# Turning rows by products with the identity in place of TensorE's transpose mode

## The edit

Two of the three places that used TensorE's transpose mode now issue an ordinary matmul with the rows as the stationary operand and the identity as the moving operand: the turning of the normalized rows and of the outputs `y` (single precision), and that of the rotated rows (half precision). The turning of the second normalized rows (`turn_near`, `turn_far`) stays as it was. As a product writes single precision, a bank holds one group of 392 columns of rotated rows where it held two of half precision; so there are twelve groups, with twelve copies by ScalarE, in place of six.

```diff
 LN1T, QK, VV, YT, PROJ, X2T, QKT, ROUTE, TOK = (
-    (0, 1), (2, 3, 4, 5), (6, 9), (7, 8), (10, 11), (13, 14), tuple(range(15, 21)), (22,), (12, 21))
+    (0, 1), (2, 3, 4, 5), (6, 9), (7, 8), (10, 11), (13, 14), tuple(range(15, 27)), (28,), (12, 27))

+def turned_by_product(nc, out, x, ident):
+
+    return nc.tensor.matmul(out, x, ident, start=True, stop=True)

-def halfwords(bank):
-
-    return bank[:].bitcast(F16)

                     pos = QKT[g]
                     act.wait_ge(full[pos % NB], fills(kind, u, pos))
-                    nc.scalar.copy(qk_t[prev][:, 2 * g * UT:(2 * g + 2) * UT].rearrange("p (g t) -> p g t", g=2),
-                                   halfwords(bank[pos % NB])[:, 0:2 * UT].rearrange("p (g t) -> p g t", g=2))\
-                      .then_inc(free[pos % NB], 1)
+                    nc.scalar.copy(qk_t[prev][:, g * UT:(g + 1) * UT], bank[pos % NB][:, 0:UT]).then_inc(free[pos % NB], 1)

                     if n == 10 and has_next:
-                        for g in range(6):
+                        for g in range(NH):
                             copy_out_qk(g)

                         for t, (at, rows) in enumerate(zip(TILE_AT, TILE_ROWS)):
-                            last = nc.tensor.transpose(out[0:KD, at:at + rows], src[0:rows, t, k * KD:(k + 1) * KD],
-                                                       ident[0:rows, 0:rows])
+                            last = turned_by_product(nc, out[0:KD, at:at + rows], src[0:rows, t, k * KD:(k + 1) * KD],
+                                                     ident[0:rows, 0:rows])

                 def transpose_qk(g):

                     pos = QKT[g]
-                    out = halfwords(room(pos))
-                    for i in range(2):
-                        for t, (to, rows) in enumerate(zip(TILE_AT, TILE_ROWS)):
-                            at = (2 * g + i) * 2 * QW
-                            src = qk[0:rows, t].rearrange("p a x -> p (a x)")[:, at:at + 2 * QW]
-                            last = nc.tensor.transpose(out[:, i * UT + to:i * UT + to + rows], src,
-                                                       ident16[0:rows, 0:rows])
+                    out = room(pos)
+                    for t, (to, rows) in enumerate(zip(TILE_AT, TILE_ROWS)):
+                        src = qk[0:rows, t].rearrange("p a x -> p (a x)")[:, g * 2 * QW:(g + 1) * 2 * QW]
+                        last = turned_by_product(nc, out[:, to:to + rows], src, ident16[0:rows, 0:rows])
                     last.then_inc(full[pos % NB], 1)

                     if n == 10 and has_next:
                         pe.wait_ge(roped, 4 * u + 8)
-                        for g in range(6):
+                        for g in range(NH):
                             transpose_qk(g)
```

## What the kernel has to compute

```python
h = patches @ W + b                                  # (64, 196, 192)
n = layernorm(h)
q, k, v = heads(n @ Wq.T), heads(n @ Wk.T), heads(n @ Wv.T)   # 12 heads of 16
q, k = apply_rope(q), apply_rope(k)
scores = einsum('bhsd,bhtd->bhst', q, k) / sqrt(16)
weights = where(causal_mask, erf(scores) + 1.0, 0.0)
y = einsum('bhst,bhtd->bhsd', weights, v) / maximum(weights.sum(-1), 1e-6)
h = h + y @ Wproj.T
h = h + ffn(layernorm(h))                            # 8 experts, 2 for each token, and a shared one
```

## Where the time went without the edit

| what | value |
|---|---|
| median of three runs | 3803.32 us (3801.85 to 3807.51) |
| the profiled execution's own time | 3803.78 us |
| its span in the trace | 3802.0 us |
| TensorE (PE) busy over the span | 3494.7 us, 92% |
| VectorE / ScalarE / GpSimd busy | 65% / 45% / 37% |
| PE busy from 1000 to 1500 us (attention) | 474.78 of 500 us |
| granted TensorE clock in that stretch | 0.80 |
| granted TensorE clock from 2400 to 3800 us (experts) | 0.99 |

### Its profile

The page is one execution under the profiler, slowest core; times in us unless marked ns, Lnnn a source line. Parts: engine busy times, 40 slices in busy tenths (PEclk is TensorE's granted clock), DMA queues, the critical chain, the costliest instruction groups (busy, mean ns, idle before and its releaser), DMA issues. The chain is left out here.

```text
span 3802.0 us, 80213 instructions
## 1 busy us (share of the span) xinstructions
PE 3494.7 (92%) x28468; PEld 2502.6 (66%) x28468; DVE 2470.2 (65%) x4827; ACT 1713.6 (45%) x3390; POOL 1419.4 (37%) x1302
## 2 busy tenths in 40 slices
PE   6999999999999999999437999989999999999997
PEld 5777777777777777777323666666666666666665
DVE  5787888888888788888665555554544444454443
ACT  3454555455455455545103444444444444454443
POOL 0222222222222222222124555035556555555555
PEclk8787788788787788887558999999999999999999
DMA  2111111111111111110102222223232323223222
GB/s 82 40 40 40 53 40 46 47 40 47 45 52 40 40 47 46 42 38 27 61 0 77 70 70 70 67 60 64 37 64 40 59 44 59 60 37 64 40 39 31
DMA packets 166703, 186.18 MB, mean 49 GB/s; under 512 B 45263, under 2 KB 145711, under 8 KB 162319
## 3 DMA queue, kind: packets, MB, share of 16 engines
q1 hardware_dynamic: 95696, 123.03, 10.0%
q0 software_dynamic: 57472, 48.46, 8.6%
q10 hardware_dynamic: 13262, 10.65, 0.8%
HBM read 107.75 MB, written 67.85 MB: 46 GB/s over the span
## 5 line engine op out<-in xcount | busy, mean ns | idle before, releaser
L1261 DVE SCALAR_TENSOR_TENSOR ffn_hidden<-ffn_up,ffn_silu 128x490 f32<-128x490 f32 (+2 forms) x534 | 358.2, 672 | 807.5 <-ACT ffn_silu L1244 710.5
L674 POOL TENSOR_TENSOR weights<-weights,x_pair 128x400 f32<-128x400 f32 x384 | 395.5, 1030 | 908.4 <-DVE weights L538 704.6
L1244 ACT ACTIVATE ffn_silu<-ffn_gate 128x490 f32<-128x490 f32 (+2 forms) x534 | 311.0, 582 | 677.6 <-PE ffn_up L1212 656.6
L590 DVE RECIPROCAL recip<-x_product 128x200 f32<-128x200 f32 x384 | 534.6, 1392 | 0.0
L1229 PE MATMUL ffn_out<-ffn_w_hi,ffn_hidden_hi 128*126 128x192 f16 (+2 forms) x2124 | 522.5, 246 | 0.0
L1231 PE MATMUL ffn_out<-ffn_w_hi,ffn_hidden_lo 128*126 128x192 f16 (+2 forms) x2124 | 522.4, 246 | 0.0
L1230 PE MATMUL ffn_out<-ffn_w_lo,ffn_hidden_hi 128*126 128x192 f16 (+2 forms) x2124 | 522.3, 246 | 0.0
L1417 POOL DMA_INDIRECT out_rows<-done,kept x256 | 417.0, 1629 | 166.1 <-issue 95.4
L1407 POOL DMA_INDIRECT tokens<-dram_x,ids x256 | 280.0, 1094 | 389.5 <-issue 255.3
L725 PE MATMUL bank<-w_qkv,normed_t 96*128 96x192 f32 (+1 forms) x1024 | 375.2, 527 | 19.0 <-ACT normed_t L379 19.0
L745 PE MATMUL bank<-w_tok,patches 128*128 128x192 f32 x1536 | 345.3, 390 | 16.8 <-DVE ident L503 16.8
(11 more groups left out here) (185 smaller groups left out, 7935.3 us busy)
## 6 DMA issues: line engine op xcount, KB each, us to landing
patches<-in_patches SPq DMA_DIRECT2D x32, 1176.0 KB, 5.1
ffn_raw<-in_w SPq DMA_DIRECT2D x18, 768.0 KB
dram_x_t<-x_t SPq DMA_DIRECT2D x32, 392.0 KB, 2.8
x_t<-dram_x_t SPq DMA_DIRECT2D x24, 512.0 KB, 5.4
base<-dram_h SPq DMA_DIRECT2D x24, 384.0 KB
out_rows<-sums ACTq DMA_DIRECT2D x24, 384.0 KB
v_held<-v SPq DMA_DIRECT2D x64, 102.0 KB, 2.3
dram_h<-h SPq DMA_DIRECT2D x32, 192.0 KB
```

Source lines behind the costliest of these rows:

```text
L590: nc.vector.reciprocal(recip[:, n % 2], x_product[:, n % 2]).then_inc(inverted, 1)
L674: nc.gpsimd.tensor_tensor(weights[:, n % 4], weights[:, n % 4], x_pair[:, n % 4, ::-1], ALU.mult)\
L1244: nc.scalar.activation(T.silu[:, m % 2, 0:n], T.gate[m % 2][:, 0:n], ACT.Silu, scale=1.0 / (TOKEN_SCALE * WEIGHT_SCALE)).then_inc(T.silued, 1)
L1261: nc.vector.scalar_tensor_tensor(T.hidden[:, m % 2, 0:n], T.up[m % 2][:, 0:n], HIDDEN_SCALE / (TOKEN_SCALE * WEIGHT_SCALE), T.silu[:, m % ...
```

## Timing with the edit

Slower: a run takes 4.7% more time than it did.

The kernel with the change takes 3972.11 us (median of 10 runs, 3959.88 to 3980.53); the kernel before, run beside it, 3797.32 us (3773.75 to 3826.17). The ratio is 1.0468, with a 95% interval of 1.0433 to 1.0502: 4.7% slower, 175 us.

What follows compares the result with a forecast made beforehand. TensorE was taken to bound the attention phase, losing time to its clock. A gain of 2.1 us less 0.9 us for copies and loading left 1.2 us over 32 turns, 38 us: 3765 us, range 3695 to 3830 us.

Steps and rivals of the forecast that it cites:

- The products stream as many columns as the transposes did.: In TensorE's turning of rows, products by the identity were taken to stream no more columns than the transposes.
- the 0.2 us a turn allowed for slower loading: In turning the normalized rows and `y`, slower loading of single-precision rows was allowed 0.2 us a turn.
- Products count toward the clock: In the attention phase, products would raise TensorE's clock: up to 3.3 us a turn, two thirds (2.1 us) taken.
- The dense transposes at 0.50: Last rotated rows: TensorE busy 1.81 of 2 us at clock 0.50, so transpose mode was said not to restore it.
- The gain was to come from the first two of these: Token products were to gain 1.8 us a turn, query, key and value products perhaps 1.5 us.
- Twelve copies cost 0.92 us more a turn, 0.7 us on the path.: ScalarE's rotated-row copies: 5.78 us instead of 4.86 us a turn; some 0.2 us returns through shorter first fill and last copy.
- The way to the other side, 3832 us.: Attention phase: clock falls and rises where it did, only 0.9 us a turn remains; slower by over 0.2% had chance 0.22.
- That TensorE bounds this phase: In the attention phase TensorE was taken as the bound, rarely waiting and losing time to its clock.

## Afterwards

### Why the prediction was wrong

The forecast was a gain of 38 us and the kernel lost 175 us. Measured one at a time, the single-precision products lost 120 us and the twelve groups of rotated rows 47 us.

**The main cause.** A product with the identity in single precision is two matmuls where the transpose was one, each with a longer weight load. With the normalized rows and `y` alone turned by products the kernel took 3937.38 us against 3817.05, 3.2% of the 4.7%. In the traces the attention phase, in which all of the change lies, grew by 134 us with both, by 95 us with the normalized rows alone and by 39 us with `y` alone. And with transposes kept but issued twice there, it took 3905.82 us, 89 of those 120 us. The groups by form show the doubling, 200 to 1700 us; first the kernel with the change:

```profile
L213 PE MATMUL bank<-ident,normed 128*96 128x128 f32 x192 | 66.9, 452 | 0.0
L213 PE MATMUL bank<-ident,normed 68*96 68x68 f32 x192 | 46.2, 344 | 0.0
```

then the kernel in which only the rotated rows are turned by products, and these still by transposes:

```profile
L716 PE MATMUL bank<-ident,normed 128*96 128x128 f32 x104 | 37.1, 428 | 0.0
L716 PE MATMUL bank<-ident,normed 68*96 68x68 f32 x104 | 33.4, 321 | 0.0
```

A turn is one of the 32 rounds of the attention phase. 192 records are eight a turn over 24 turns, 104 are four over 26: the mean record is some 6% longer, and there are twice as many. The stage grew from 2.11 to 3.83 us a turn, all of it at a granted clock of 0.50.

The Trainium skill, "FP8 and Floating Point Precision", section "TensorE Precision Notes", says that a true FP32 product takes four passes through the array. The trace has two matmul records to a single-precision product and one to a transpose, which agrees in direction; passes within a record are not seen here.

**"The products stream as many columns as the transposes did."** This is the step that failed first. It held in half precision, where 48 matmuls a turn stayed 48. In single precision it was out by two, and the 0.2 us a turn allowed for slower loading, worked out from no row, stood against 2.2 us measured in the two stages. The trace of before already told it: the query, key and value products (eight calls a turn for the wide part and eight for the narrow one, 512 in all) stand there as 1024 records.

**Products count toward the clock, up to 3.3 us a turn, of which two thirds were taken.** This failed too; none of it was gained. With only the rotated rows turned by products in twelve groups the kernel took 3864.31 us, and with the same twelve groups in transpose mode 3875.35 us: 0.3% apart, within their intervals. The clock fell 1.2 to 3.0 us into the turning in both, the turning took 6.88 and 6.89 us, and the time at 0.50 was 25.4 and 26.1 us of a turn, against 22.5 before. In single precision, transposes issued twice had 27.6 us of a turn at 0.50 and products 29.0. The dense transposes at 0.50 had been read as proof that the mode kept the clock down; what they proved was only that this stretch runs at 0.50. With the whole change 28.5 us of a turn are at 0.50, and the stages whose work is unchanged are 1.8 us longer: the query, key and value products went from 11.19 to 11.55 us, the token products from 10.55 to 11.24, scores and attention from 19.86 to 20.62. The gain was to come from the first two of these.

The Trainium skill, "TensorE: Matmul & The Clock Gate", section "Part 4: PE-mode transpose", says that the full clock does not engage for transpose mode, as it does not count as busy in the same way. In the trace of before this holds for the normalized rows, which were turned at 0.50, but not for `y`, which was turned by transposes at 1.00 (1040 to 1042 us). And the products put in place of the transposes at 0.50 ran at 0.50 too, so nothing came of the rule here.

**Twelve copies cost 0.92 us more a turn, 0.7 us on the path.** The mechanism was right and the size too small: a copy took 484 ns where 482 had been taken, but the stage grew by 1.23 us, from 5.60 to 6.83. By itself this part of the change made the kernel 1.3% slower (3864.31 against 3817.05 us), some 41 us of it by the stage and the rest elsewhere in the turn.

**The way to the other side, 3832 us.** The prediction's other outcome was that the clock falls and rises where it did and that only the copies and the loads remain. That the clock would not be lifted was right; that it falls and rises at the same places was not (the time at 0.50 grew from 22.5 to 28.5 us of a turn), and the size fell short by the second matmul of each single-precision product and by the 1.8 us a turn that the other stages lost.

That TensorE bounds this phase was right: it stays 92% busy, and the work added to it lengthened the kernel.

### What to carry to other kernels

Before a transpose is replaced by a product with the identity, count the matmul records of an ordinary product of that type in the trace: here a single-precision one had two, and turning took 3.83 us in place of 2.11. A stretch at the lower clock tells that the clock is low there, not why; test the supposed reason with two variants that differ in it alone: here twelve groups of rotated rows took 3875.35 us in transpose mode and 3864.31 us as products. An output in a wider type fills a bank with fewer columns and so needs more copies: twelve of 484 ns in place of six of 810 ns made a stage 1.2 us longer.

### What the runs showed that was not expected

Time added to a turn cost more than itself. Turning only `y` by products added 0.44 us a turn to its stage, 14 us over 32 turns, but the kernel took 1.29% longer (0.66 to 1.92%, so at least 25 us). In the trace the turn is 1.31 us longer, 0.70 us of it in the token products. Of their groups of twelve in the first half, 10 of 53 took over 3 us, where 2 of 54 did before; in one such group the clock fell from 1.00 to between 0.54 and 0.61.

The parts of the change don't add up as timed: 3.07% for the normalized rows alone and 1.29% for `y` alone, but 3.18% for both together. Up to the last attention products they do add up in the traces, of one execution each: 95 and 39 us, and 134 us together. What follows is the same work in all of them, but took 2000 and 1985 us in the two kernels with one part, against 1964 us with both and 1966 us before. The two ran on another chip than the kernel with both; whether that is why was not tested. With the rotated rows the sum fails in the attention phase itself: 55 us for them alone and 134 us for the rest, but 157 us for the whole change.

That the clock falls and rises at other places in a turn once the work in it grows is what the traces show; which rule sets the place was not tested and stays open.
